# Two buffers by parity for the summed rows of a graph kernel's dense units

**Trace summary.** How to read it: one execution, slowest core, us unless ns; L and a number is a source line. 1 busy time by engine, 2 the same in 40 slices (tenths; PEclk the granted TensorE clock), 3 DMA queues, 4 the chain that set the end, 5 groups by cost and what they waited for, 6 DMA issues and landing times. The chain is left out here.

```text
span 14148.0 us, 221230 instructions
## 1 busy us (share of the span) xinstructions
PE 8522.4 (60%) x38799; PEld 5881.6 (42%) x38898; DVE 7383.9 (52%) x20918; ACT 5007.7 (35%) x11696; POOL 7447.6 (53%) x7460
## 2 busy tenths in 40 slices
PE   6665467444554674575576467544444458888855
PEld 2131355344443553454455355333333323444444
DVE  7765256355662221222222356677777755555556
ACT  0000133245552232232233256455555532222267
POOL 1747775564326765765775765333333347665400
PEclk9975577666665686677677677666666667888866
DMA  7000256345552573474466367533333322334467
GB/s 301 2 3 5 89 177 216 123 142 168 176 166 80 174 240 121 150 229 160 129 217 205 113 229 270 168 115 114 112 113 114 115 76 77 107 118 134 140 224 246
DMA packets 1169327, 2072.17 MB, mean 146 GB/s; under 512 B 283809, under 2 KB 292530, under 8 KB 1156370
## 3 DMA queue, kind: packets, MB, share of 16 engines
q1 hardware_dynamic: 662400, 1128.29, 25.4%
q10 hardware_dynamic: 268534, 564.37, 10.3%
q0 software_dynamic: 238336, 378.92, 9.7%
HBM read 1358.91 MB, written 773.68 MB: 151 GB/s over the span
## 5 line engine op out<-in xcount | busy, mean ns | idle before, releaser
L639 POOL DMA_INDIRECT agg<-y_rows,s_idx x3136 | 3230.9, 1030 | 3442.7 <-DVE s_idx L1404 1373.6
L886 PE MATMUL o_bank<-w_r,h_t 128*128 128x128 f32 x12544 | 2419.6, 353 | 0.0
L886 PEld LDWEIGHTS o_bank<-w_r,h_t 128*128 128x128 f32 x12544 | 2056.9, 249 | 494.6 <-issue 494.0
L1599 DVE TENSOR_TENSOR total<-o_bank,agg_in 128x512 f32<-128x512 f32 (+1 forms) x1568 | 1035.1, 687 | 1699.4 <-DMA agg_in<-agg 1245.8
L1043 ACT ACTIVATE h_t<-ht_bank 128x512 f32<-128x512 f32 (+1 forms) x1568 | 872.5, 592 | 2485.2 <-PE ht_bank L877 2327.4
L883 PE MATMUL o_bank<-b_parts,ones_parts 3*128 3x512 bf16 (+1 forms) x1568 | 741.0, 473 | 1593.5 <-ACT h_t L1043 1266.1
L630 POOL DMA_INDIRECT gath<-node_a,g_idx x1176 | 1127.2, 959 | 516.6 <-issue 336.6
L789 PE MATMUL edge_bank<-w_l,run 128*128 128x128 f32 x4704 | 932.1, 373 | 659.7 <-DVE run L1415 659.0
L970 ACT ACTIVATE y_rows<-edge_bank,inv 128x128 f32<-128x128 f32 x2352 | 662.9, 371 | 1808.6 <-PE edge_bank L789 1659.9
L781 PE MATMUL edge_bank<-ident,gath 128*128 128x128 f32 x2352 | 525.1, 373 | 1255.3 <-DMA gath<-node_a,g_idx 564.5
L877 PE MATMUL ht_bank<-ident,h_in 128*128 128x128 f32 x6272 | 1084.2, 327 | 289.0 <-issue 163.8
(11 more groups left out here) (257 smaller groups left out, 14947.1 us busy)
## 6 DMA issues: line engine op xcount, KB each, us to landing
agg_in<-agg SPq DMA_DIRECT2D x1560, 256.0 KB
node_a<-h_out ACTq DMA_DIRECT2D x780, 256.0 KB
h_in<-node_a SPq DMA_DIRECT2D x780, 256.0 KB
node_x<-h_out ACTq DMA_DIRECT2D x392, 256.0 KB
node_b<-h_out ACTq DMA_DIRECT2D x392, 256.0 KB
h_in<-node_x SPq DMA_DIRECT2D x390, 256.0 KB
h_in<-node_b SPq DMA_DIRECT2D x390, 256.0 KB
agg<-zeros ACTq DMA_DIRECT2D x96, 1024.0 KB
```

Of the source, the lines that this page charges most:

```text
L639: pool.indirect_dma_start(agg[order(r)], bass.IndirectOffsetOnAxis(s_idx[q][:, k:k + 1], 0), y_rows[q][:, k, :], None, bounds_check=N - 1, ...
L886: last = pe.matmul(o_bank[s][0:p, j * P:(j + 1) * P], h_t[s][:, j, 0:p], w_r[r][:], start=False, stop=j == RPP - 1, skip_group_check=True)
L1599: dve.tensor_tensor(flat(total[s], p), o_bank[s][0:p, :], flat(agg_in[s], p), ALU.add).then_inc(sum_ready[s], 1)
```

**Old kernel.**

| what | value |
|---|---|
| time, median of 3 (lowest, highest) | 14144.15 us (14106.0, 14144.74) |
| profiled execution: its own time, its span | 14149.78 us, 14148.0 us |
| busy PE / DVE / ACT / POOL | 8522.4 / 7383.9 / 5007.7 / 7447.6 us |
| indirect scatters into agg (L639, POOL) | 3136, mean 1030 ns |
| the sum (L1599, DVE) | 1568, mean 687 ns, 1035.1 us busy |
| DMA, mean over the span | 146 GB/s |
| granted TensorE clock, mean | 0.705 of full speed |

**Reference program.**

```python
def sage_conv(h, W_l, W_r, bias):                       # rounds 0 to 5, with variations
    agg = jax.ops.segment_sum(h[src], dst, num_segments=n) * inv_deg[:, None]
    return jax.nn.relu(agg @ W_l + h @ W_r + bias)
...
# round 6: attention over 4 heads, edges taken in the order of src
feat_aggr = (num / denom[:, :, None]).reshape(n, H * DS)
h = jax.nn.relu(feat_aggr + x @ W1.T + b1)
# round 7: transformer convolution, then batch norm over all nodes
out = agg + x @ Wskip.T + bskip
...
x = _layernorm(x + layer(x))
```

**Patch.**

`agg_in` becomes `agg_both`, with two buffers a group; unit u uses the one of its parity, by an address computed from the loop's register where u is a register. The load of unit u now waits for the landing of the load of unit u - 1 and for the sum of unit u - 2. The last stage (`out_unit`) keeps using the first buffer and its waits.

```diff
-        h_in, agg_in, res_in = sb2("h_in", [P, RPP, P]), sb2("agg_in", [P, RPP, P]), sb2("res_in", [P, RPP, P])
+        h_in, agg_both, res_in = sb2("h_in", [P, RPP, P]), sb2("agg_both", [P, 2, RPP, P]), sb2("res_in", [P, RPP, P])
+        agg_in = [t[:, 0] for t in agg_both]
...
+        def agg_at(s, p, u):
+
+            if isinstance(u, int):
+                return flat(agg_both[s][:, u & 1], p)
+            return agg_both[s][0:p, bass.ds(u & 1, 1)].rearrange("p o j f -> p (o j f)")
+
...
                 def unit(u, r=r, res_of=res_of):
                     for s in range(2):
-                        sp.wait_ge(sum_ready[s], sum_ready.at(r, u))
+                        sp.wait_ge(agg_loaded[s], agg_loaded.at(r, u))
+                        sp.wait_ge(sum_ready[s], sum_ready.at(r, u - 1))
                         sp.sem_inc(sp_turn, 1)
-                        sp.dma_start(flat(agg_in[s], width(u, s)), group_dram(agg[order(r)], u, s)).then_inc(agg_loaded[s], 16)
+                        sp.dma_start(agg_at(s, width(u, s), u), group_dram(agg[order(r)], u, s)).then_inc(agg_loaded[s], 16)
...
-                        dve.tensor_tensor(flat(total[s], p), o_bank[s][0:p, :], flat(agg_in[s], p), ALU.add).then_inc(sum_ready[s], 1)
+                        dve.tensor_tensor(flat(total[s], p), o_bank[s][0:p, :], agg_at(s, p, u), ALU.add).then_inc(sum_ready[s], 1)
```

**Forecast.** The DVE sum's 1245.8 us of load waits was the ceiling, of value only where the previous sum holds the load and dense units set the pace. Gain 60 to 100 us against registers 50 to 80: -20 us or so, 14125 us (14050 to 14200).

**After the run.** New time over old: 1.0038, so close to no change.

The changed kernel takes 14186.73 us (median of 11 runs, 14162.22 to 14219.72), the kernel before 14137.95 us (11 runs): 1.0038 of before, 95% interval 1.0028 to 1.0049. The medians are 49 us apart; by the ratio it is 0.38% slower (0.28 to 0.49). The forecast was 14125 us, 14050 to 14200: the time lies inside that range, but on the other side of the time before.

What follows compares the result with a forecast made beforehand.

Steps and rivals of the forecast that it cites:

- 1245.8 us of waits for the load: DVE sum `total<-o_bank,agg_in` waiting for its load, 490 waits: the ceiling, not the gain.
- The gain of 60 to 100 us: Earlier agg loads on SP: about 18 us a SAGE round, 60 to 100 us over six; none in the GAT round.
- The 1.8 us: Late in SAGE rounds: agg pair leaves up to 1.8 us late, for the half dozen edge pairs with four units.
- The 0.5 us: SP's second agg load, held by the previous unit's sum: 0.5 us for some 15 edge pairs a SAGE round.
- The price of the registers: Parity addresses on DVE and SP, one more SP wait: 0.03 to 0.05 us per sum or load, 50 to 80 us.
- 20 us faster: Whole kernel: gain against register cost, -20 us or so; faster by over 0.3% had chance 0.31.
- The way to slower: Registers cost 0.1 us before every sum and load, earlier loads only share DMA queues: 14200 us; slower by over 0.3%: 0.22.
- Crowded queues or a slower clock: Rival posed after the measurement: earlier loads crowd queues or change PE's rhythm and the granted clock; registers cheap; no chance given.

**Why the prediction was wrong.**

The main cause: the sum's address depends on the parity, so DVE computes it in register instructions, and these stood behind the wait for the load. Each landing was followed by 0.2 us of register work (0.222 us from landing to sum for group 0, 0.024 before; 0.173 and 0.080 for group 1), at some 300 units a group where the sum waits for the load. The same work alone, with one buffer and the old waits, costs 0.32% (0.22 to 0.42) of the 0.38% that the change cost. With it ahead of the waits the changed kernel falls from 1.0038 to 1.0011 of before, the kernel with old waits from 1.0037 to 1.0014, the one with one buffer from 1.0032 to 1.0005: 0.23 to 0.27% each time. The edit that does it moves this work and leaves 0.02 us less of it a unit; the way from landing to sum is back at 0.024 and 0.080 us.

**That most of the 1245.8 us of waits for the load is no gain was right.** After the change the sum still waited 1231.2 us for its loads.

**The gain of 60 to 100 us was the step that failed.** The prediction took 0.5 us for each of some 15 bursts a round, by which the sum of the unit before holds the second load of a pair back, and 1.8 us more for each burst of four, straight to the end. The new waits earned nothing that can be measured: 1.0037 of before without and 1.0038 with them, 1.0014 without and 1.0011 with them once DVE's addresses are computed ahead; each pair leaves room for 0.16% at most, and 60 to 100 us would have been 0.4 to 0.7%.

The 1.8 us were no wait for a sum. In the stretch that they were read from, SP had issued the h loads by 7444.10 and issued the agg loads at 7446.61. The sum that this issue waits for had ended at 7445.42. SP meanwhile read the bounds of the next burst from the table: two TENSOR_LOADs of `unit_end`, 0.28 and 0.27 us, with the instructions around them. In the second half of round 4, 13 of the 49 pairs of loads stand behind such a reading. They left 2.50 us after h before the change (median) and 2.76 us after it.

The 0.5 us were there, but SP paid for them. Its loads' addresses and one more wait come first: the other 36 pairs left 0.68 us after h before, 0.92 us after the change (medians). The gap between the two loads of a pair fell from 0.58 to 0.33 us (means of all 49), as much as the first load had lost. With the same edits on SP but the old wait for the sum, the delays were 0.90 and 0.38 us: the new waits themselves won 0.05 us a pair there, not 0.5.

Two more things keep the gain small. The load now waits for the landing of the load one unit back, and that is the event which starts the sum it used to wait for; so it can leave earlier only by about the length of that sum, 0.7 us. In the same stretch, 28 of 98 loads left before the sum one unit back had ended (none before the change). And the sum then meets the next limit. The timeline of the changed kernel shows both:

```profile
7706.18 0.93 SPq L561 DMA_DIRECT2D h_in<-node_b  x2
7708.40 0.69 DVE L1607 TENSOR_TENSOR total<-o_bank,agg_both 128x512 f32<-128x512 f32 x1 [6.58 <-DMA agg_both<-agg]
7708.53 1.50 SPq L568 DMA_DIRECT2D agg_both<-agg  x2
...
7709.61 0.69 DVE L1607 TENSOR_TENSOR total<-o_bank,agg_both 128x512 f32<-128x512 f32 x1 [0.52 <-DMA agg_both<-agg]
...
7712.21 0.69 DVE L1607 TENSOR_TENSOR total<-o_bank,agg_both 128x512 f32<-128x512 f32 x1 [1.91 <-PE o_bank L894]
```

SP was free of h at 7707.11 (two issues, 0.93 us, from 7706.18), and the agg loads left at 7708.53, 0.13 us after the sum had begun. The sum they feed began at 7712.21 when its product was done on PE, which itself had waited for the sum of 7708.40. Over the span the sum waited for PE 29 times and 33.1 us, 7 times and 6.3 us before.

**The price of the registers was right in the total and wrong in size and place.** The prediction took 0.03 to 0.05 us a sum or load and 50 to 80 us in all. The instructions are 45 and 71 ns, and they stand in a row behind the landing, 0.2 us; what reached the end was 43 us for DVE's (0.32%) and 52 us with SP's (0.37%, intervals that overlap). That is half of the 87 us which 0.20 and 0.09 us make at 300 units; that the rest is absorbed where the edge work sets the pace is likely, but not shown. The prediction looked for the cost in round 6, where DVE is the busiest and the sum hardly waits for the load: behind the wait the registers lengthened that round by no more than 4 us (2487.0 us before, 2487.6 to 2491.1). They cost where DVE idles for 6 us and then starts. So against costs of the foreseen size stood no gain that can be measured, and 20 us faster became 49 us slower.

**The way to slower was the nearest.** It had 0.1 us of register work ahead of every sum and load, also in rounds 6 and 7, and 14200 us; the time is 14186.73 us. It was near by luck in part: the work is 0.2 us and costs at the landings, and next to nothing in round 6.

**Crowded queues or a slower clock do not explain it.** The kernel with the old waits issues no load earlier and is as slow; the one with early loads and the addresses ahead has lost most of the loss. The granted clock fell in single stretches (0.85 to 0.80 in round 4's second half), but with the register work alone, one buffer and the old waits, it was 0.85 there and 0.705 over the span, as before, and the kernel was still 0.32% slower.

Left open: part of the last 0.11% (0.02 to 0.20), some 16 us, with the addresses ahead. Some 10 us of it lie in round 6, which took 2497.2 to 2499.3 us in all four kernels with the addresses ahead and 2487.6 to 2491.1 us in the three with them behind; the idle time there stands in front of the first small DVE operation after the statistics (39.5 us over the round, instead of 29.0), and why it grows is not shown. DVE's "issue" time before the sum, 85 us over before, is no sign of the loss: with one buffer, the old waits and the work ahead it is 551.5 us, and that kernel is at 1.0005 (0.9995 to 1.0015).

**What to carry to other kernels.**

A buffer picked by a loop register has a price at each use, and it is paid behind the wait if the address is computed behind it; count the queue's own instructions between the event and the operation, and compute addresses before waiting. Before a wait is loosened, ask which event the new one waits for: the landing of the load one unit back is what starts the sum that the old one waited for, so there was only the sum's own length to win. Before a delay of a queue is called a wait, look for the queue's own instructions in it: 1.8 us of the prediction were the reading of a table. Computing ahead is not free either; it cost 10 us in the round where DVE is the busiest. A row of the waits that doubles need not be the loss: PE's wait for the sum went from 323.5 to 708.2 us, and stayed at 696.9 us when most of the loss was gone, while its wait for h_t fell from 1266.1 to 923.1 us.

**What the runs showed of the hardware.**

Where a wait is given ahead of an instruction with a computed address, the register instructions start behind the wait and follow one by one: 45 ns, 64 to 71 ns, and then the sum, 0.19 us from the first one's start and 0.222 us from the landing (median). With the address ready the sum of group 0 starts 0.024 us after the landing. By the Trainium skill, "Vector Engine (DVE) Microarchitecture Reference", section "1.2 Instruction fetch and dispatch (NX sequencer)", the semaphore wait of an instruction is taken before its opcode is read. The trace fits this, as the ALU_OP starts only after the idle time of 6.6 us, 0.03 us behind the landing; when the opcode was read it does not show.

On SP the same address made the two loads' own register instruction 60 ns instead of 37, with a further one of 37 ns a unit, and the issue 348 ns instead of 333. With the further wait, the first load of a pair left 0.92 us after h instead of 0.68.

Reading two values of the table `unit_end` between bursts took SP two TENSOR_LOADs of 0.28 and 0.27 us, and with the instructions around them the loads left 2.5 us after h.
